# Column sums of the dispatch weights: eight half-precision matmuls on ones, or GpSimd additions and one single-precision matmul

## The diff under test

For each group GpSimd adds the four token tiles of `disp` in single precision into `run_sum`, in three additions; TensorE then sums over the partitions with one single-precision matmul on ones. `disp_subtract` of the next group, which writes the same tiles, and the slot results that reuse the room of `disp` wait for the additions; the additions of a group wait for the sum matmul of the group before. GpSimd's own work on the slots, `slots_low`, stands between them in the order shown.

```diff
--- before.py
+++ after.py
@@ -327,6 +327,8 @@
         cmax_step = sem("cmax_step")
         max_mm = sem("max_mm")
         sum_mm = sem("sum_mm")
+        rows_added = sem("rows_added")
+        rows_step = sem("rows_step")
         max_col = sem("max_col")
         sums_inverted = sem("sums_inverted")
         disp_shift = sem("disp_shift")
@@ -541,13 +543,36 @@
                                         ALU.subtract).then_inc(head_lo, 1)
 
 
-            for g in range(MC):
+            def add_rows(g):
+                if g:
+
+                    pool.wait_ge(sum_mm, g)
+                else:
+                    pool.wait_ge(z_rows, QT)
+                pool.wait_ge(disp_exp, 2 * g + 1)
+                nc.gpsimd.tensor_tensor(run_sum[:, :], disp[:, 0, :], disp[:, 1, :], ALU.add).then_inc(rows_added, 1)
+                pool.wait_ge(rows_added, 2 * g + 1)
+                pool.wait_ge(disp_exp, 2 * g + 2)
+                nc.gpsimd.tensor_tensor(run_sum[:, :], run_sum[:, :], disp[:, 2, :], ALU.add).then_inc(rows_step, 1)
+                pool.wait_ge(rows_step, g + 1)
+                nc.gpsimd.tensor_tensor(run_sum[:, :], run_sum[:, :], disp[:, 3, :], ALU.add).then_inc(rows_added, 1)
+
+            def slots_low(g):
                 pool.wait_ge(slot_hi, g + 1)
                 for e in range(2 * g, 2 * g + 2):
                     last = nc.gpsimd.tensor_tensor(
                         slots_16[:, e, 1, :, :], slots[g][:, :, (e % 2) * ES:(e % 2 + 1) * ES],
                         slots_16[:, e, 0, :, :], ALU.subtract)
                 last.then_inc(slot_lo, 1)
+
+            add_rows(0)
+            add_rows(1)
+            add_rows(2)
+            slots_low(0)
+            add_rows(3)
+            slots_low(1)
+            slots_low(2)
+            slots_low(3)
 
         @block.scalar
         def _(act):
@@ -1342,6 +1367,7 @@
                 if g:
 
                     dve.wait_ge(disp_lo, 2 * (g - 1) + half + 1)
+                    dve.wait_ge(rows_added, 2 * (g - 1) + half + 1)
                 dve.wait_ge(max_mm, 2 * g + 2)
                 tiles = slice(2 * half, 2 * half + 2)
                 nc.vector.tensor_tensor(disp[:, tiles, :], L[:, g, tiles, :],
@@ -1370,6 +1396,7 @@
                 if g == 2:
 
                     dve.wait_ge(disp_lo, 2 * MC)
+                    dve.wait_ge(rows_added, 2 * MC)
                 dve.wait_ge(sums_inverted, 4 * (g + 1))
                 dve.wait_ge(slot_mm, 4 * g + c + 1)
                 nc.vector.tensor_tensor(slots[g][:, c, :], psum[:, 6 + c % 2, :], slot_factors[g % 2][:, :],
@@ -1825,14 +1852,11 @@
 
             def dispatch_sums(g):
 
-                pe.wait_ge(disp_lo, 2 * g + 2)
+                pe.wait_ge(rows_added, 2 * g + 2)
                 if g:
                     pe.wait_ge(sums_inverted, 4 * g)
-                for q in range(QT):
-                    for part in range(2):
-                        last = nc.tensor.matmul(psum[:, 3, :], one16, disp_16[g % 2][part][:, q, :],
-                                                start=q + part == 0, stop=q + part == QT)
-                last.then_inc(sum_mm, 1)
+                nc.tensor.matmul(psum[:, 3, :], ones, run_sum[:, :], start=True, stop=True).then_inc(sum_mm, 1)
+                pe.wait_ge(disp_lo, 2 * g + 2)
 
             def slot_products(g, c):
                 if 4 * g + c >= 2:
```

## The computation

```python
xn = rmsnorm(x, norm_gamma)
sn = rmsnorm(slot_embeds, slot_norm_gamma)
logits = jnp.einsum('bnd,esd->bnes', xn, sn)
dispatch = jax.nn.softmax(logits, axis=1)              # over the 512 tokens
combine = jax.nn.softmax(logits.reshape(b, n, e * s), axis=-1)
slots = jnp.einsum('bnd,bnes->besd', xn, dispatch)     # 8 experts x 256 slots
h = gelu(jnp.einsum('besd,edh->besh', slots, w1) + b1)
eo = jnp.einsum('besh,ehd->besd', h, w2) + b2
out = jnp.einsum('bmd,bnm->bnd', eo.reshape(b, e * s, DIM), combine)
```

## The kernel as it stood

| | |
|---|---|
| median of 3 runs | 821.87 us (820.94 to 857.75) |
| profiled execution, its own time | 821.89 us |
| its span, slowest core (core 7) | 820.1 us |
| spans of the 8 cores | 816.9 to 820.1 us |
| mean granted TensorE clock | 0.995 to 1.000 |
| TensorE matmul busy | 790.3 us (96%) |
| VectorE busy | 604.1 us (74%) |
| ScalarE busy | 465.6 us (57%) |
| GpSimd busy | 197.2 us (24%) |
| one GpSimd addition into run_sum (L527), mean of 64 | 1997 ns |

### One profiled run, no edit

One profiled execution on the slowest core, in us unless ns is written; L12 is line 12 of the kernel. 1 busy time (PEld: TensorE's weight loads), 2 busy tenths in 40 slices (PEclk: granted clock), 3 DMA queues, 4 the chain that ended last, 5 costly groups with the idle time before them and its releaser, 6 DMA issues.

```text
span 820.1 us, 13055 instructions; the slowest of 8 cores (816.9 to 820.1 us)
## 1 busy us (share of the span) xinstructions
PE 790.3 (96%) x5410; PEld 500.6 (61%) x5410; DVE 604.1 (74%) x688; ACT 465.6 (57%) x648; POOL 197.2 (24%) x94
## 2 busy tenths in 40 slices
PE   7999999999999989999988799999999999999997
PEld 5544444474444434457466655555688888888885
DVE  5977777788877887677599898988676746665662
ACT  3211111136556778736499745667486867686772
POOL 0000000003999986820067500004220000000000
PEclk9999999999999999999999999999999999999999
DMA  6422222222656222242720000001274476447610
GB/s 178 171 102 103 103 103 103 103 103 63 201 201 214 77 93 102 103 133 82 182 100 2 2 2 1 1 1 52 103 230 147 151 244 225 139 152 257 204 55 14
DMA packets 18059, 94.34 MB, mean 115 GB/s; under 512 B 2384, under 2 KB 2896, under 8 KB 8272
## 3 DMA queue, kind: packets, MB, share of 16 engines
q1 hardware_dynamic: 18000, 93.50, 34.4%
HBM read 89.04 MB, written 0.26 MB: 109 GB/s over the span
## 4 chain that ended last, share of the span: by engine, by line
PE 77%; DVE 9%; ACT 8%; issue 4%; SPq 1%; DMA 1%; DVEq 0%; ACTq 0%
PE psum L1508 23%; PE psum L1510 23%; PE psum L1509 23%; ACT A L710 2%; ACT S L636 1%; ACT A L651 1%; SPq L489 1%; PE psum L1746 1%; PE psum L1533 1%; DVE A L1203 1%; DVE S L1109 1%; PE psum L1947 1%; DVE S L1129 1%; PE psum L1833 1%; PE psum L1851 1%
## 5 line engine op out<-in xcount | busy, mean ns | idle before, releaser
L562 ACT ACTIVATE whi<-raw 128x2048 f16<-128x2048 f32 x52 | 99.1, 1906 | 178.1 <-PE psum L1510 148.1
L527 POOL TENSOR_TENSOR run_sum<-run_sum,S 128x512 f32<-128x512 f32 x64 | 127.8, 1997 | 215.3 <-DVE A L1070 197.3
L921 DVE SCALAR_TENSOR_TENSOR wlo<-raw,whi 128x2048 f16<-128x2048 f32 x50 | 120.8, 2416 | 45.3 <-ACT whi L562 45.3
L1508 PE MATMUL psum<-whi,A 128*128 128x512 f16 x288 | 109.2, 379 | 4.3 <-DVE A L1114 3.1
L1510 PE MATMUL psum<-whi,A 128*128 128x512 f16 x288 | 109.1, 379 | 0.0
L1509 PE MATMUL psum<-wlo,A 128*128 128x512 f16 x288 | 109.1, 379 | 0.0
L1508 PE MATMUL psum<-A,whi 128*128 128x512 f16 (+1 forms) x288 | 102.4, 355 | 0.3 <-DVE A L950 0.3
L1509 PE MATMUL psum<-A,whi 128*128 128x512 f16 (+1 forms) x288 | 102.3, 355 | 0.0
L1510 PE MATMUL psum<-A,wlo 128*128 128x512 f16 (+1 forms) x288 | 102.3, 355 | 0.0
L1508 PE MATMUL psum<-S,whi 128*128 128x256 f16 (+1 forms) x304 | 84.6, 278 | 1.0 <-DVE S L950 1.0
L1508 PE MATMUL psum<-S,A 128*128 128x256 f16 (+1 forms) x416 | 83.5, 236 | 1.4 <-POOL A L540 1.0
(11 more groups left out here) (201 smaller groups left out, 1540.9 us busy)
## 6 DMA issues: line engine op xcount, KB each, us to landing
raw<-in_ctx_stream SPq DMA_DIRECT2D x31, 1024.0 KB, 5.7
raw<-in_first_stream SPq DMA_DIRECT2D x16, 1024.0 KB, 10.1
A<-in_first_stream SPq DMA_DIRECT2D x16, 1024.0 KB, 15.9
S<-in_second_stream SPq DMA_DIRECT2D x8, 1024.0 KB, 6.7
raw<-in_square_stream SPq DMA_DIRECT2D x5, 1024.0 KB, 5.7
S<-in_slot_embeds SPq DMA_DIRECT2D x4, 1024.0 KB, 9.6
S<-A SPq DMA_DIRECT2D x32, 128.0 KB, 2.3
A<-in_x SPq DMA_DIRECT2D x4, 256.0 KB, 6.8
```

The costliest lines, as they stand in the source:

```text
L527: nc.gpsimd.tensor_tensor(run_sum[:, :], run_sum[:, :], S[:, tile, :], ALU.add).then_inc(sum_kept, 1)
L562: nc.scalar.activation(flat(w[u][0]), raw[u], ACT.Copy, scale=1.0 if n == N_WQ else UP).then_inc(split_hi, 1)
L921: nc.vector.scalar_tensor_tensor(flat(w[u][1]), raw[u], UP, flat(w[u][0]), ALU.mult, ALU.subtract).then_inc(split_lo, 1)
L1508: nc.tensor.matmul(out_, lhs[0], rhs[0], start=start, stop=False)
```

## Measured

The edit hardly moved the run time (+0.32%).

The changed kernel took 824.4 us in the median against 821.82 us for the kernel before in the same series: 1.0032 of before, 95% interval 1.002 to 1.0044, which is 2.6 us more. A few executions of all these kernels are disturbed and far longer; the ratios leave them out. The profiled execution took 824.77 us, with a span of 822.9 us on its slowest core.

What follows compares the result with a forecast made beforehand. The prediction took TensorE to bound the kernel around the change. From 821.9 us it added 5.1 for the late slot product (gain of groups 0 and 1 included) and subtracted 1.3 for groups 2 and 3: 825.7 us, range 822.8 to 828.5.

Steps and rivals of the forecast that it cites:

- The matmul: On TensorE, one single-precision matmul of 512 columns takes 0.89 us per group in place of eight matmuls' 1.73 us.
- The first addition and the first wait: On VectorE, group 2's subtraction waits for group 1's first addition on GpSimd, until about 536.6 us instead of 532.37.
- The second wait: On VectorE, the second half of group 2's subtraction waits for all three additions, until about 540.3 us instead of 534.81.
- The reciprocals: On VectorE, group 0's reciprocals move by 5.5 to 6 us, from 537.55 to about 543.9, ending about 547.
- The next slot product: On TensorE after the spreading, it starts at 549.4 us instead of 544.27: 5.1 late, groups 0 and 1's gain included.
- What groups 2 and 3 give back: Later TensorE sums recover up to 1.7 us; counted as 1.3 because VectorE has little slack there.
- undisturbed additions: GpSimd's additions at 1.28 us each would make the kernel about 2.8 us slower.
- slowed additions: GpSimd's additions slowed from 1.28 to 2 us would make the kernel about 5 us slower.
- gain of 0.85 us a group, 3.4 us in all: TensorE's saving from one matmul for eight, over four groups, if nothing else waits; kept whole, it would give 818.5 us.

## Review

### Why the prediction was right

Forecast were 825.7 us, 822.8 to 828.5; measured 824.4 us, 1.0032 of before with an interval of 1.002 to 1.0044. The kernel before took 821.82 us in the same series.

**The main cause.** The logits of group 2, less their column maxima, are written into the tiles from which GpSimd adds group 1. These additions share one buffer with group 0's total, so they wait for group 0's sum matmul, which TensorE issues only after the last logits. VectorE therefore stood idle 4.31 us and then 0.73 us for additions, and since it works in the order of its program, the last column maximum and the reciprocals of group 0 came 5.4 us late, and TensorE ran dry for 3.88 us waiting for that maximum. With this one matmul moved ahead of the last logits, and nothing else, the kernel took 0.9988 of before (0.9978 to 0.9997) for 1.0032: 3.6 us less. With a second total buffer and the matmul where it was, it took 1.0001 (0.9992 to 1.001). Both remove the wait, and with it the whole loss.

**Step by step.** Times are those of the two profiles, which agree to 0.02 us from 525 us up to the wait.

- *The matmul.* The forecast gave the single-precision matmul of 512 columns 0.89 us for the 1.73 us of the eight. It takes 0.86 us. Right.
- *The first addition and the first wait.* Forecast: the subtraction of group 2 starts near 536.6 us in place of 532.37. It started at 536.75. Right.
- *The second wait.* Forecast: the second half of the subtraction at about 540.3 us, with additions partly slowed. It was 539.91 us; they took 1.26, 1.27 and 1.61 us. Right to 0.4 us.
- *The reciprocals.* Forecast: start near 543.9, end near 547. They started at 542.64 and ended at 546.02. This term was mis-sized: 0.4 us of the 1.3 comes from the second wait, and 0.9 us from the way behind it, for which the forecast had 3.6 us; VectorE needs 2.7 us for it in both kernels (534.81 to 537.55 us before, 539.91 to 542.64 after). The forecast's own 5.5 to 6 us, added to 537.55, would also have given 543.1 to 543.6 and not 543.9.
- *The next slot product.* Forecast: 549.4 us, 5.1 late. It started at 548.42, 1.0 us earlier than forecast, through the step before. Counted from the same earlier reduction of VectorE in both profiles it is 4.45 us late; that count has in it 0.29 us which the forecast did not see, told below.
- *What groups 2 and 3 give back.* Forecast 1.3 us of a possible 1.7. Measured 4.45 - 3.09 = 1.36 us. Right.

The sum with the measured terms is +3.1 us between the two profiles, against the forecast +3.8: 1.0 us too much at the reciprocals, 0.3 us missing. By the ratio of all runs the change is +2.6 us; the half microsecond between the two profiles and the ratio is not resolved. The forecast also said that undisturbed additions would give +2.8 us; two of the three that VectorE waited for were undisturbed.

**What the forecast did not see.** It counted on slowed additions, not on a slowed VectorE. First, GpSimd's additions and VectorE's operations slow each other. With the additions running but read by nobody, not tied to the matmuls, and the eight old matmuls in place, the kernel took 1.0016 of before (1.0007 to 1.0026). With those additions cut to 64 of 512 columns, it took 0.9999 (0.9988 to 1.0009). That is about 1.3 us for running beside VectorE. In the changed kernel most of this price is not paid, because VectorE stands idle in the very time in which the additions of group 1 run; only those of group 0 cost it 0.29 us. That the price nearly vanished is luck, as far as the forecast goes. Take away the wait by a second buffer and the price appears: the kernel came out at 821.1 us, where I had expected 819.4. So the wait costs less than its 5 us, and hides a second cost. Second, after the wait TensorE ran the first 8 matmuls at a spacing of 0.43 us for 0.22, at a granted clock of 0.51 (1.2 GHz). Filling the wait with 34 extra matmuls brought the clock back and no time: 1.0034 (1.0021 to 1.0047), since the spreading of the maxima behind waited for VectorE anyway. This was close: with the wait and the eight matmuls, twelve matmuls ran at the lower clock and held the sum of group 1 for about 1.6 us.

**Where the gain of 0.85 us a group, 3.4 us in all, went.** It shows only where TensorE is what ends last. From the spreading of the last maxima to the close of the stage, in which the sums of groups 2 and 3 stand, the profiles with the eight matmuls take 47.36 us (the kernel before, and the one with short additions) and those with the one matmul 46.08 us (the changed kernel, the one with two total buffers and the one with the matmul moved): 1.28 us of a possible 1.7. Ahead of the spreading the sum of group 1 must wait for the reciprocals of group 0 (1.52 us in the profile with two total buffers), so most of the saving of the first two groups turns into idle time. In all the one matmul is worth 1.2 us without the wait (1.0001 with two total buffers, for 1.0016 with the additions unread and the eight matmuls). With the wait in place, the eight matmuls put back cost 3 to 4 us (826.79 and 827.78 us in two executions, 5.8 and 6.8 us above the kernel before on that chip, for the 2.6 of the change): the first sum then stands inside the chain that holds VectorE (0.88 us), and the lower clock reaches the chain.

### What to carry to other kernels

When work moves from a busy engine to an idle one through a single buffer, look for where the consumer stands in its own engine's order, not how long the moved work takes: here additions of 1.3 us each held up VectorE for 5 us because one matmul of 0.86 us stood nearly 9 us too late in the queue. Price the moved work twice, once for its own length and once for what it does to the engine beside it, and time it for when that engine waits or runs operations that it does not disturb (here reductions, and operations with an input in PSUM). A saving on the busiest engine counts for the groups in which that engine ends last, which in this stage were two of four.

### What the runs showed of the hardware

GpSimd and VectorE get in each other's way by kind of operation. Beside an addition on GpSimd, VectorE's operations with both inputs in SBUF grew: the column maximum of two tiles from 0.69 to 1.18 and 1.32 us, the split from 1.22 to 1.58 us. The subtraction with one input in PSUM kept its 1.21 us, and so did the reductions their 0.67 us and the reciprocals from PSUM their 3.38 us. GpSimd's addition grew from 1.27 to 2.09 us in return. A small operation can be hit as well: the row bias, 4 numbers per partition, took 0.55 us for 0.17.

The sizes fit one side waiting until the other is done. The maximum of 1.32 us started at 536.52 us, when an addition had 0.77 us to run (it ended at 537.29 us), and 0.77 + 0.69 is 1.46, which is 0.14 us more than it took. The same sum is 0.14 us too large for the maximum of 1.18 us (0.63 + 0.69) and for the split (0.50 + 1.22), and 0.15 us for the row bias (0.53 + 0.17) and for the addition of 2.09 us, which started with 0.97 us of a split to go (0.97 + 1.27). So in this kernel a blocked operation can be priced as the rest of the blocker plus its own length, less 0.14 us.

The Trainium skill, page "SBUF — State Buffer", section "🔬 SBUF: two separate sides", says that VectorE and GpSimd share one pair of ports which whoever starts first holds for its whole instruction, and that a VectorE operation with two SBUF inputs takes part in this against a GpSimd operation that reads SBUF. The traces agree, with the numbers above. The Trainium skill, same page, section "Who interferes with whom", says that on trn2 reductions never contend and that a tensor-scalar operation can, where it runs in a mode that uses both port pairs. The traces agree for the reductions, with 0.67 us unchanged; the 0.55 us of the row bias fits, though no trace shows the mode in which it ran.
